# Convolution by three products of even and odd blocks, its input prepared group by group

**Profile.** How to read it: one execution, slowest core, us unless ns; L and a number is a source line. 1 busy time by engine, 2 the same in 40 slices (tenths; PEclk the granted TensorE clock), 3 DMA queues, 4 the chain that set the end, 5 groups by cost and what they waited for, 6 DMA issues and landing times.

```text
span 552.2 us, 7024 instructions
## 1 busy us (share of the span) xinstructions
PE 537.5 (97%) x2550; PEld 449.0 (81%) x2550; DVE 286.1 (52%) x451; ACT 159.3 (29%) x261; POOL 107.9 (20%) x71
## 2 busy tenths in 40 slices
PE   8699999999999999999999999999999999999994
PEld 6588888888888888888888888888888888888883
DVE  5977374444646535474444646535474444646323
ACT  5544133231232322133231232322133231132211
POOL 0342222221122221022221122221022221022220
PEclk9899999999999999999999999999999999999998
DMA  8951411405023050411305032050511303020101
GB/s 283 413 205 77 179 52 38 154 38 192 38 87 115 27 191 38 178 51 42 149 38 191 38 102 99 28 191 38 184 45 41 150 38 114 38 95 40 57 7 69
DMA packets 14554, 57.30 MB, mean 104 GB/s; under 512 B 1745, under 2 KB 2257, under 8 KB 12625
## 3 DMA queue, kind: packets, MB, share of 16 engines
q1 hardware_dynamic: 14544, 57.19, 28.1%
HBM read 40.41 MB, written 16.78 MB: 104 GB/s over the span
## 4 chain that ended last, share of the span: by engine, by line
PE 93%; DVE 2%; issue 2%; DMA 1%; POOL 1%; SPq 0%; POOLq 0%; DVEq 0%; ACT 0%
PE z_ps L232 62%; PE conv_ps L232 15%; PE side L232 8%; PE m_ps L232 7%; DVE yT_lo L472 1%; DMA x_in<-in_xc 1%; POOL x_keep L651 0%; DVE xs_lo L472 0%; DVE yt L492 0%; DVE y L483 0%; DVE toep_lo L472 0%; DVE x_keep L643 0%; POOLq L35 0%; DVE zb L514 0%; DVEq L35 0%
## 5 line engine op out<-in xcount | busy, mean ns | idle before, releaser
L232 PE MATMUL z_ps<-wt_hi,yT_hi 128*128 128x512 f32 x512 | 200.5, 392 | 4.9 <-DVE yT_lo L472 4.9
L232 PE MATMUL z_ps<-wt_lo,yT_hi 128*128 128x512 f32 x512 | 200.0, 391 | 0.0
L232 PE MATMUL z_ps<-wt_hi,yT_lo 128*128 128x512 f32 x512 | 199.8, 390 | 0.0
L651 POOL TENSOR_TENSOR x_keep<-x_keep,zb 128x1024 f32<-128x1024 f32 x29 | 69.8, 2406 | 382.0 <-DVE zb L514 382.0
L232 PEld LDWEIGHTS z_ps<-wt_hi,yT_hi 128*128 128x128 f32 x512 | 96.5, 189 | 25.8 <-POOL wt_lo L663 5.3
L232 PEld LDWEIGHTS z_ps<-wt_hi,yT_lo 128*128 128x128 f32 x512 | 96.4, 188 | 20.6
L232 PEld LDWEIGHTS z_ps<-wt_lo,yT_hi 128*128 128x128 f32 x512 | 96.6, 189 | 20.3
L381 ACT ACTIVATE squares<-zb 128x1024 bf16<-128x1024 f32 x31 | 32.8, 1059 | 259.5 <-DVE zb L514 253.9
L483 DVE TENSOR_TENSOR y<-conv_ps,row_add 128x512 f32<-128x512 f32 x63 | 43.5, 691 | 115.4 <-PE conv_ps L232 109.9
L514 DVE TENSOR_TENSOR zb<-z_ps,b_rows 128x512 f32<-128x512 f32 x60 | 40.9, 682 | 67.6 <-PE z_ps L232 67.6
L364 ACT ACTIVATE yT_hi<-yt 128x512 fp32r<-128x512 f32 x64 | 40.2, 628 | 110.5 <-DVE yt L492 110.5
(11 more groups left out here) (61 smaller groups left out, 416.8 us busy)
## 6 DMA issues: line engine op xcount, KB each, us to landing
x_keep<-in_x SPq DMA_DIRECT2D x32, 512.0 KB, 3.8
out<-x_keep SPq DMA_DIRECT2D x31, 512.0 KB, 2.6
x_in<-in_xc SPq DMA_DIRECT2D x15, 1040.0 KB, 5.7
stage<-in_w SPq DMA_DIRECT2D x4, 512.0 KB, 7.3
x_keep<-in_w SPq DMA_DIRECT2D x4, 512.0 KB, 12.5
x_in<-in_xc SPq DMA_DIRECT2D x4, 260.0 KB, 4.7
zb<-in_toep SPq DMA_DIRECT2D x4, 128.0 KB, 4.6
b_rows<-in_b SPq DMA_DIRECT2D x1, 512.0 KB, 10.9
```

The costliest lines, as they stand in the source:

```text
L232: mm = pe.matmul(ps, a, b, start=(first and i == 0 and k == 0), stop=(last and i == len(pairs) - 1 and k == 2))
L651: pool.tensor_tensor(x_keep[:, par, w, :], x_keep[:, par, w, :], zb[:, w, :], ALU.add).then_inc(x_added, 1)
```

**Timings so far.**

| what | value |
|---|---|
| time, median of 3 runs | 554.69 us (554.3 to 555.53) |
| profiled execution: time, span | 553.95 us, 552.2 us |
| TensorE busy | 537.5 us (97%) |
| VectorE busy | 286.1 us (52%) |
| ScalarE busy | 159.3 us (29%) |
| GpSimd busy | 107.9 us (20%) |
| chain that ended last, by engine | PE 93%, DVE 2%, issue 2%, DMA 1%, POOL 1% |
| chain, by tile of TensorE | z_ps 62%, conv_ps 15%, side 8%, m_ps 7% |
| longest wait of TensorE | z_ps for yT_lo, once, 4.9 us |

**Reference program.**

```python
c = conv1d(x, weight, padding=4, groups=4) + (cond @ c_weight.T)[:, :, None] + bias[:, None]
z = einsum('bsd,od->bso', c, W) + b                  # 1024 -> 1024
u = einsum('bsd,edr->ebsr', c, A)                    # 8 x 16 = 128 columns
m = einsum('ebsr,ero,e->bso', u, B, p_scores)        # 128 -> 1024
gamma = minimum(0.5 * norm(z) / (norm(m) + 1e-6), 1.0)   # norms over the last axis
out = x + z + gamma * m
```

**Change tried.** Each group's input is stored as even blocks E (65 a sequence) and odd blocks O (64). With Toeplitz matrices T0 and T1, even outputs are T0 E + T1 O and odd outputs T0 O + T1 E'. They are now made as (T0+T1) O, kept in `odd_ps`, plus T0 (E-O) and T1 (E'-O), where E' is E moved by one block: three products of 256 columns each, 9 matmuls a group. GpSimd makes the two differences (`differ`), VectorE for the very first group. VectorE takes (T0+T1) O out of PSUM with the row term (`odd_part`) and adds it to the two others. Input is loaded, differenced and split group by group, in two buffers; each load waits until the low parts of the group two before are made. The groups of the convolution stand at other places among z's parts, the orders of VectorE, ScalarE, GpSimd and of the DMA queue change with them, and at the start two parts of the first z come ahead of conv(0, 2).

```diff
+
+I = J // 2
+ODD, EVEN = NB * I, NB * (I + 1)
+RAW = EVEN + 3 * ODD
...
-        toep_hi, toep_lo = (sb(f"toep_{h}", [P, G, 2, P], F32R) for h in ("hi", "lo"))
+        toep_hi, toep_lo = (sb(f"toep_{h}", [P, G, 3, P], F32R) for h in ("hi", "lo"))
...
+        x_in = sb("x_in", [P, 2, RAW])
         x_keep = sb("x_keep", [P, 2, W2, L])
-        xs_hi, xs_lo = (sb(f"xs_{h}", [P, G, NB, JE], F32R) for h in ("hi", "lo"))
+        xs_hi, xs_lo = (sb(f"xs_{h}", [P, 2, 3 * ODD], F32R) for h in ("hi", "lo"))
+        odd_part = sb("odd_part", [P, NB, I])
         y = sb("y", [P, 2, NB, J])
         yt = sb("yt", [P, 2, NB, J])
         yT_hi, yT_lo = (sb(f"yT_{h}", [P, 2, KT, W2 * P], F32R) for h in ("hi", "lo"))
         u_hi, u_lo = (sb(f"u_{h}", [P, W2 * P], F32R) for h in ("hi", "lo"))
...
-        conv_ps = [ctx.enter_context(nc.psum_tensor(f"conv_ps{i}", [P, BANK], F32)) for i in range(3)]
+        conv_ps = [ctx.enter_context(nc.psum_tensor(f"conv_ps{i}", [P, 2, NB, I], F32)) for i in range(2)]
+        odd_ps = ctx.enter_context(nc.psum_tensor("odd_ps", [P, NB, I], F32))
...
-            def load_xc(t, par):
+            def load_group(t, g):
                 at = snapped(t)
-                sp.dma_start(x_in[:, par, :, :, :].rearrange("p g n j -> p (g n j)"),
-                             xc[bass.ds(at, 1), :, :].rearrange("a p l -> (a p) l")).then_inc(xc_loaded[par], 16)
+                sp.wait_ge(x_lo_ready, snapped(group_count(t, g) - 2))
+                sp.dma_start(raw(t, g)[:, 0:EVEN + ODD],
+                             xc[bass.ds(at, 1), :, g * (EVEN + ODD):(g + 1) * (EVEN + ODD)
+                                ].rearrange("a p l -> (a p) l")).then_inc(group_loaded[g % 2], 16)
...
+            load_first(0)
+            sp.dma_start(squares[:, :], rows[:, 0:G * P]).then_inc(rows_loaded, 16)
+            sp.dma_start(small[:, :], rows[:, G * P:]).then_inc(rows_loaded, 16)
+            load_first(1)
+            for k in range(2):
                 load_w(k)
-            load_xc(1, 1)
+            for g in range(2, G):
+                load_first(g)
+            for k in range(2, 4):
+                load_w(k)
             sp.dma_start(b_rows[:, :], ffn_b.rearrange("(a o) -> a o", a=1).partition_broadcast(P)
                          ).then_inc(b_rows_loaded, 16)
+            for g in range(2):
+                load_group(1, g)
+            for k in range(4, WCH - 1):
+                load_w(k)
+            sp.wait_ge(x_lo_ready, 3)
...
             sp.dma_start(b_nat, ffn_bm).then_inc(b_loaded, 16)
-            sp.wait_ge(x_lo_ready, G)
-            load_xc(2, 0)
-            sp.wait_ge(x_lo_ready, split_count(1, 1))
-            load_xc(3, 1)
+            for g in range(2, G):
+                load_group(1, g)
+            for g in range(2):
+                load_group(2, g)
...
             def step(t, par, turn):
-                for w in range(W2):
-                    refill(t, par, w, turn)
-                split = snapped(split_count(t, 1))
-                sp.wait_ge(x_lo_ready, split)
-                if not (isinstance(t, int) and t + 2 >= STEPS):
-                    load_xc(t + 2, par)
-                for w in range(W2):
-                    store(t - 1, 1 - par, w)
+                more = not (isinstance(t, int) and t == STEPS - 1)
+                store(t - 2, par, 1)
+                for g in range(2):
+                    if more:
+                        load_group(t + 1, g)
+                    refill(t, par, g, turn)
+                store(t - 1, 1 - par, 0)
+                for g in range(2, G):
+                    if more:
+                        load_group(t + 1, g)
...
-            def conv_group(t, g):
-                return three(conv_bank(t, g).rearrange("p (n j) -> p n j", n=NB),
-                             [(toep_hi[:, g, c, :], toep_lo[:, g, c, :],
-                               xs_hi[:, g, :, c:c + J], xs_lo[:, g, :, c:c + J]) for c in range(2)]
-                             ).then_inc(conv_done, 1)
-
             def conv(t, g):
-                if g % 2 == 0:
-                    pe.wait_ge(x_lo_ready, split_count(t, g // 2))
-                pe.wait_ge(conv_biased, 4 * t + 1 if g == 3 else 4 * t - 4 + (4, 2, 3)[g])
-                conv_group(t, g)
+                pe.wait_ge(x_lo_ready, group_count(t, g))
+                if not (isinstance(t, int) and (t, g) == (0, 0)):
+                    pe.wait_ge(odd_biased, group_count(t, g) - 1)
+                if not (isinstance(t, int) and t == 0 and g < 2):
+                    pe.wait_ge(conv_biased, group_count(t, g) - 2)
+                for c, ps in enumerate((odd_ps, conv_ps[g % 2][:, 0, :, :], conv_ps[g % 2][:, 1, :, :])):
+                    cols = slice(c * ODD, (c + 1) * ODD)
+                    mm = three(ps.rearrange("p n i -> p (n i)") if c else ps[:, :, :].rearrange("p n i -> p (n i)"),
+                               [(toep_hi[:, g, c, :], toep_lo[:, g, c, :],
+                                 xs_hi[:, g % 2, cols], xs_lo[:, g % 2, cols])])
+                    if c == 0:
+                        mm.then_inc(odd_done, 1)
+                mm.then_inc(conv_done, 1)
...
+            pe.wait_ge(toep_ready, 1)
+            conv(0, 0)
+            pe.wait_ge(rows_loaded, 32)
             for g in range(G):
+                mm = pe.matmul(side[:, N * g:N * (g + 1)], cw_nat[:, g, :], cond_nat, start=True, stop=True)
+            mm.then_inc(rows_summed, 1)
+            pe.wait_ge(toep_ready, 2)
+            conv(0, 1)
+            for part in range(2):
+                first_z(0, 0, part)
+            for g in range(2, G):
                 pe.wait_ge(toep_ready, g + 1)
-                pe.wait_ge(x_lo_ready, g + 1)
-                conv_group(0, g)
-                if g == 0:
-                    pe.wait_ge(rows_loaded, 32)
-                    for gg in range(G):
-                        mm = pe.matmul(side[:, N * gg:N * (gg + 1)], cw_nat[:, gg, :], cond_nat,
-                                       start=True, stop=True)
-                    mm.then_inc(rows_summed, 1)
-            for part in range(4):
-                first_z(0, 0, part)
+                conv(0, g)
+                first_z(0, 0, g)
+            conv(1, 0)
             first_z(1, 0, 0)
-            conv(1, 0)
             first_z(1, 0, 1)
...
                 u(f, fp)
-                for part in range(4):
+                for part in range(3):
                     z(f, fp, 0, 0, part)
+                conv(t, 0)
+                z(f, fp, 0, 0, 3)
                 for part in range(3):
                     z(f, fp, 0, 1, part)
-                conv(t, 0)
+                conv(t, 1)
                 z(f, fp, 0, 1, 3)
                 m(f, 0)
-                conv(t, 1)
-                z(f, fp, 1, 0, 0)
+                for part in range(2):
+                    z(f, fp, 1, 0, part)
                 conv(t, 2)
-                z(f, fp, 1, 0, 1)
-                conv(t, 3)
                 for part in range(2, 4):
                     z(f, fp, 1, 0, part)
+                conv(t, 3)
                 for part in range(4):
                     z(f, fp, 1, 1, part)
                 m(f, 1)
...
-            def x_high(t, par, gp):
-                gs = slice(2 * gp, 2 * gp + 2)
-                copy(xs_hi[:, gs, :, :], x_in[:, par, gs, :, :]).then_inc(x_hi_ready, 1)
+            def x_high(t, g):
+                if isinstance(t, int) and (t, g) == (0, 0):
+                    act.wait_ge(first_differences, 2)
+                else:
+                    act.wait_ge(differences_ready, 2 * group_count(t, g) - 2)
+                if not (isinstance(t, int) and t == 0 and g < 2):
+                    act.wait_ge(conv_done, group_count(t, g) - 2)
+                copy(xs_hi[:, g % 2, :], windows(t, g)).then_inc(x_hi_ready, 1)
+
+            def toep_high(g):
+                act.wait_ge(toep_summed, g + 1)
+                copy(toep_hi[:, g, :, :], toep_nat[:, g, :, :]).then_inc(toep_hi_ready, 1)
...
-            for g in range(G):
-                act.wait_ge(first_x_loaded[g], 16)
-                copy(xs_hi[:, g, :, :], x_in[:, 0, g, :, :]).then_inc(x_hi_ready, 1)
-                act.wait_ge(toep_loaded[g], 16)
-                copy(toep_hi[:, g, :, :], toep_nat[:, g, :, :]).then_inc(toep_hi_ready, 1)
+            for g in range(2):
+                x_high(0, g)
+                toep_high(g)
+            w_high(0)
+            w_high(1)
             y_high(0, 0, 0)
-            w_high(0)
+            x_high(0, 2)
+            toep_high(2)
             y_high(0, 0, 1)
-            w_high(1)
             w_high(2)
             w_high(3)
+            x_high(0, 3)
+            toep_high(3)
             y_high(0, 0, 2)
+            x_high(1, 0)
             y_high(0, 0, 3)
-            act.wait_ge(xc_loaded[1], 16)
-            act.wait_ge(conv_done, 4)
-            for gp in range(2):
-                x_high(1, 1, gp)
+            x_high(1, 1)
```

(249 more changed lines are left out.)

29 lines of the change are left out of this document (11 added, 18 removed).

**Effect.** New time over old: 1.0049, so close to no change.

The changed kernel took 557.32 us (median of 5 runs, 556.98 to 558.22) against 554.69 us before: 1.0049 times the time before, 95% interval 1.0034 to 1.0065. The profiled execution took 556.98 us, its span was 555.1 us.

What follows compares the result with a forecast made beforehand. TensorE was taken to bound the steps, at 33.1 us each, and other engines the start. From 554.7 us, 20 saved in the steps and 5 lost at the start gave 539.7; predicted 539.5 us, range 531 to 553.

Steps and rivals of the forecast that it cites:

- A convolution group costs 1.08 us, where it cost 1.41: On TensorE, 9 matmuls of 256 columns replace 6 of 512; a group falls from 1.41 to 1.08 us, saving 0.33.
- That saves 20 us in the steps: On TensorE, 0.33 us saved per convolution group counts in full over the 60 groups of steps 1 to 15: 20 us.
- 5 us are lost at the start: At the start, z begins about when it did, but conv(0, 2), conv(0, 3) and conv(1, 0) wait for inputs: 5 us.
- The work of the steps fits beside TensorE: In the steps VectorE, ScalarE and GpSimd have room for added work; finish(f, 1) slides some 7 us into the next step.
- The feared ring of loads: In the steps, two 4.7 us loads and strictly ordered work close a 34 us ring; about 571 us; chance of slower 0.16.

**Why the prediction was wrong.**

The prediction was 539.5 us, faster, and the kernel took 557.32, 0.5% slower than before. The main cause is the start: up to the first full step the changed kernel takes 14.8 us longer than the kernel before (68.95 for 54.12 us in the traces), and the 14 full steps give back only 12.5. What fills the start is the work that the change puts ahead of the first convolutions on GpSimd and VectorE, and the order in which the engines and the DMA queue hold their work. A kernel with the order changed, and with its operands moved as told below, took 547.18 us; without the added differences and sums it took 540.19. Below, conv(t, g) is group g of step t.

- "A convolution group costs 1.08 us, where it cost 1.41": right. The trace has 1.05 us.
- "That saves 20 us in the steps": 18.5 of these fall to the 14 full steps, and that is too large by 6 us, because of something that the prediction took as given, that z, m and u would keep their rates. The change resized tensors, and all that are declared behind the input buffer moved to addresses 32 bytes past a multiple of 64. There z's and m's 108 matmuls a step take 233.3 ns instead of 227, so a step saves 0.89 us and not 1.33. With 480 unused bytes added, and no instruction changed, the step fell from 32.22 to 31.78 us, 1.33 less than before the change, as forecast, and the whole from 557.32 to 552.14 us; the kernel before with 32 unused bytes went from 554.79 to 562.74 us.
- "5 us are lost at the start": the step that failed; 14.8 were lost. The prediction had conv(0, 2), conv(0, 3) and conv(1, 0) wait for their inputs. The mechanism, late inputs, was right, but of the three conv(0, 2) did not wait and the other two waited 2.20 and 1.03 us, and the prediction followed the start no further. TensorE waited 9.65 us between its first z and the first full step, two thirds of it later than that: 3.36 us before conv(1, 1), 1.33 and 1.73 before the first step's two m.
- Parts of the start's loss were taken back by runs. Two loads of step 1 sat in the DMA queue on a wait for the wrong groups, and parts of w and a behind them; with the wait corrected and nothing else changed the changed kernel took 554.67 us, 2.65 less. With that wait corrected, the 480 bytes added and another order of the same splits on ScalarE and VectorE the time was 547.18 us, 4.96 less than with the 480 bytes alone. From there the differences of the first two steps and the sums of Toeplitz matrices, left out, were worth 6.99 us (540.19 us): the largest part measured, the work that the change puts ahead of the first convolutions. The first full step came at 71.19 us with the 480 bytes alone, at 65.98 with the wait and the order changed too, and at 58.75 without the work.
- What was taken for a cause and was worth little: the place of the first z between the groups (556.31 us with z behind all four groups of step 0, 1.0 less), and the half clock of TensorE (556.17 us, 1.15 less, with warming matmuls, which compute nothing that is used, in the changed kernel; and no gain in the one with the new order, 547.94 for 547.18). With warming matmuls in the changed kernel TensorE waited 10.88 us behind its first z instead of 9.65, and the half clock came back between 27 and 36 us (granted 0.81 there).
- "The work of the steps fits beside TensorE": right. The chain never leaves TensorE in the steps, though VectorE waits up to 7.3 us for the roots of GpSimd, and the last `finish` of a step begins 6.8 us into the next one, as forecast (7). The feared ring of loads, 34 us a step, did not close: a step took 32.22 us, and a group's load lands in 2.9 us and not 4.7.
- Still open: the kernel without that work reaches its first full step at 58.75 us, 4.6 later than before the change, although its first z begins at 17.30 us, where before the change it began at 19.30. What those 4.6 us are was not tried. The 6.99 us were measured with the new order; in the changed kernel's own order work and order overlap, and their shares cannot be read apart. Nor were the differences left out without the sums, so how much of the 6.99 us is GpSimd's own time, and how much is VectorE held up by it, is not shown.

**What to carry to other kernels.**

A saving on the engine that bounds the steps has to be set against what prepares its operands before the first step, where the same preparation has nothing to hide behind: here 14 steps at 0.9 us against 14.8 us once. Follow the start to the first full step and not to the first stall, queue by queue, and ask what stands behind each wait in an in-order queue. And when a change resizes a tensor, compare the duration of instructions that it did not touch.

**What the hardware showed.**

The place of operands in SBUF changes the rate of f32 matmuls, in both kernels. With `yT` and all behind the input buffer at multiples of 64 bytes (by the declared sizes), z's and m's matmuls of 512 columns take 226.7 to 228 ns and those of 256 columns (u, and after the change the convolution) 119.6 to 120.0; 32 bytes on, 233.3 and 116.7, in a fixed ratio of two. Long ones lose 2 to 3%, short ones gain 2.5%. Only the places 32 bytes past a multiple of 64 and multiples of 512 for `yT` were run. The matrices of w, A, B and the convolution are declared ahead of the input buffer and did not move, so in z and m it was the stationary operand alone that moved (`yT`, `u`), the one loaded as weights, and in u the other one. Six matmuls of the convolution of before, also of 512 columns, took 1.41 us, 235 ns each, at either place. Whether the operand's own address counts or its place against the other operand's was not tried. The Trainium skill, on its page "TensorE: Matmul & The Clock Gate" (Part 1), gives N / 2.4 GHz and about 2.5 ns from start to start of back-to-back matmuls at the full clock, 215.7 ns for 512 columns; these matmuls, each with a weight load of its own, take 226.7 at the least, or 233.3, and the measurement decides.

VectorE's low parts and GpSimd's instructions hold each other up. The instructions of the changed kernel that write the input and its low parts (duration in ns: shortest, median, longest):

```profile
L739 POOL TENSOR_TENSOR x_in<-x_in x122: 676/691/1481, 7.1 to 490.5; 128x256 f32<-128x256 f32 x122
...
L525 DVE TENSOR_TENSOR xs_lo<-x_in,xs_hi x62: 918/954/3154, 5.3 to 505.3; 128x768 fp32r<-128x768 f32 x62
```

The same low part takes 0.95 us, 1.44 beside a difference, and once 3.15; the same difference 0.69 or up to 1.48. The one of 3.15 us stands beside GpSimd's add of x and z:

```profile
504.70 2.90 POOL L723 TENSOR_TENSOR x_keep<-x_keep,zb 128x1024 f32<-128x1024 f32 x1 [10.52 <-DVE zb L572]
505.27 3.15 DVE L525 TENSOR_TENSOR xs_lo<-x_in,xs_hi 128x768 fp32r<-128x768 f32 x1
```

With the new order of the start a low part of 3.12 us stands beside GpSimd's low parts of w, two in 5.68 us. The Trainium skill, on its page "SBUF — State Buffer" (SBUF: two separate sides), states that a VectorE operation with two SBUF inputs and a GpSimd operation that reads SBUF need one shared pair of ports, and that the later one waits for the whole of the other's instruction; the trace agrees: the low part of 3.15 us ended at 508.42 us, 0.82 after GpSimd's add, where alone it takes 0.95.
